# Four-layer graph network: where the relation counts, a zero fill and two index lists are handled

**Profile.** One profiled execution on the slowest core, in us unless ns is written; L12 is line 12 of the kernel. 1 busy time (PEld: TensorE's weight loads), 2 busy tenths in 40 slices (PEclk: granted clock), 3 DMA queues, 4 the chain that ended last, 5 costly groups with the idle time before them and its releaser, 6 DMA issues. The chain is left out here.

```text
span 6336.6 us, 84284 instructions
## 1 busy us (share of the span) xinstructions
PE 3965.5 (63%) x16962; PEld 2615.5 (41%) x16962; DVE 3891.3 (61%) x12524; ACT 1969.8 (31%) x4351; POOL 3033.6 (48%) x2764
## 2 busy tenths in 40 slices
PE   0577733332699974589644457778564777777740
PEld 0355532221377763544444346667321333333320
DVE  7566657774488854644444446666596666666656
ACT  0454522322122221255444432222363222222210
POOL 0656626666666500000355548888402565666630
PEclk9788865555799998999766779998897888888875
DMA  6466646654445546867555557777694111111139
GB/s 216 118 137 141 142 128 192 186 178 141 112 127 139 144 164 206 276 227 228 195 175 176 170 154 131 130 131 130 176 371 160 24 31 32 35 38 38 39 130 376
DMA packets 972277, 957.72 MB, mean 151 GB/s; under 512 B 208975, under 2 KB 659295, under 8 KB 971855
## 3 DMA queue, kind: packets, MB, share of 16 engines
q1 hardware_dynamic: 676703, 615.07, 33.4%
q0 software_dynamic: 131904, 146.31, 11.5%
q10 hardware_dynamic: 163376, 193.25, 8.6%
HBM read 547.91 MB, written 440.47 MB: 156 GB/s over the span
## 5 line engine op out<-in xcount | busy, mean ns | idle before, releaser
L709 POOL DMA_INDIRECT at_first_table<-n_h,n_first_edge x784 | 805.4, 1027 | 1497.3 <-ACT n_h L277 904.2
L2481 PE MATMUL e_m<-e_by_rel,rel_w 128*128 128x512 f32 x1568 | 767.5, 646 | 5.1 <-issue 5.1
L2395 DVE SCALAR_TENSOR_TENSOR e_by_rel<-e_y,e_part_t 128x512 f32<-128x512 f32 x784 | 477.1, 681 | 388.4 <-DMA sum_high_table<-e_res,e_target 320.0
L701 POOL DMA_INDIRECT e_xs<-x_table,e_idx x392 | 377.5, 963 | 435.6 <-DMA e_idx<-idx_table 299.7
L709 POOL DMA_INDIRECT rel_sum_table<-e_res,e_again x392 | 395.6, 1009 | 388.1 <-DMA e_again<-row_tab_table 251.7
L701 POOL DMA_INDIRECT e_x<-x,e_idx x392 | 404.0, 1031 | 337.0 <-DMA e_idx<-idx_table 160.8
L701 POOL DMA_INDIRECT e_hs<-h_table,e_idx x392 | 420.1, 1072 | 221.5 <-issue 116.3
L987 PE MATMUL n_m<-n_mean,n_pick 128*128 128x129 f32 x784 | 204.7, 442 | 453.3 <-DVE n_pick L1052 274.7
L2481 PEld LDWEIGHTS e_m<-e_by_rel,rel_w 128*128 128x128 f32 x1568 | 323.3, 212 | 382.8 <-issue 382.8
L987 PEld LDWEIGHTS n_m<-n_mean,n_pick 128*128 128x128 f32 x784 | 175.6, 329 | 482.3 <-DVE n_pick L1052 290.1
L1955 PE MATMUL n_o<-w_center_cat,n_h2t 128*128 128x128 f32 x784 | 173.3, 390 | 320.5 <-ACT n_h2t L1922 269.0
(11 more groups left out here) (373 smaller groups left out, 10161.4 us busy)
## 6 DMA issues: line engine op xcount, KB each, us to landing
x_table<-n_x ACTq DMA_DIRECT2D x294, 256.0 KB
n_x<-x_table SPq DMA_DIRECT2D x294, 256.0 KB
e_hd<-at_first_table SPq DMA_DIRECT2D x196, 256.0 KB
e_keep<-col_tab_table SPq DMA_DIRECT2D x294, 128.0 KB
mean_runs_table<-e_packed SPq DMA_DIRECT2D x196, 130.0 KB
n_mean<-mean_runs_table SPq DMA_DIRECT2D x392, 65.0 KB
at_first_table<-prep_zero ACTq DMA_DIRECT2D x1, 25088.0 KB
e_edge<-edge128T SPq DMA_DIRECT2D x98, 256.0 KB
```

The lines of the kernel that those rows point to most:

```text
L701: pool.indirect_dma_start(out=tile[:, t, :], out_offset=None, in_=table, in_offset=bass.IndirectOffsetOnAxis(ap=idx[:, col + t:col + t + 1 ...
L709: pool.indirect_dma_start(out=table, out_offset=bass.IndirectOffsetOnAxis(ap=idx[:, t:t + 1], axis=0), in_=tile[:, t, :], in_offset=None, ...
L2395: ins = dve.scalar_tensor_tensor(at(by_rel, u - 5)[:, r, :], flat(ps_y), float(r), at(part_t, u - 5)[:, :], ALU.is_equal, ALU.mult)
L2481: ins = pe.matmul(flat(at(ps_m, u - 6)), k.rel_w[:, r, :], at(by_rel, u - 6)[:, r, :], start=(r == 0), stop=(r == RELS - 1))
```

**Old kernel.**

- time (median of 3): 6305.19 us
- the profiled execution's own time: 6339.22 us
- its span: 6336.6 us
- mean granted TensorE clock: 0.809 of full speed
- busy share of the span: PE, DVE, ACT, POOL: 63%, 61%, 31%, 48%
- DMA: 957.72 MB, mean 151 GB/s
- VectorE's last list operation in prepare: at 142.71 us
- first normalization on VectorE in mean_edges: at 159.62 us
- window 0 to 100 us: DMA share, GB/s: 0.85, 299
- window 1800 to 2200 us (attention_edges): PE busy: 98 to 99 of each 100 us
- window 2800 to 3000 us (feed_forward): PE, DVE busy: 100, 42 of each 100 us
- window 5500 to 5600 us (relation_edges): PE, DVE, POOL busy; clock: 75.4, 66.9, 61.2 us; 0.83

**Reference program.**

```python
h = relu(layernorm(x))
x = x + mean_layer(h, edge_attr_128, src, dst)        # segment mean of [h[src], e] @ W1 + b1
h = relu(layernorm(x))
x = x + attention_layer(h, src, dst)                  # segment softmax, batchnorm, feed-forward, batchnorm
h = relu(layernorm(x))
x = x + gated_layer(h, edge_attr_32, src, dst)        # segment sum of (h@Wn)[src] * (e@We)
h = relu(layernorm(x))
for r in range(8):                                    # relation layer
    mask = (edge_type == r)
    sums = segment_sum((h @ weight[r])[src] * mask, dst)
    counts = segment_sum(mask, dst)
    out += where(counts > 0, sums / max(counts, 1), 0)
x = x + out + bias
```

**Modification.** Six edits, each shown in its core:

1. Prepare no longer computes `inv_rel`. The same VectorE operations run in feed_forward, a few after each step's own work, with five hand-overs to TensorE for transposes. The result stays in SBUF (`k.inv_rel`), and so does the list of scatter rows (`k.scat_placed`). `row_tab` has six lists, not eight.
2. The zero fill of `at_first` is issued after two small ones, and its wait moves from the end of prepare to the first scatter of mean_nodes.
3. In attention_edges the loads of `hd`, `keep`, `row` and `group_keep` move from SyncE to ScalarE, and the zero fill of `rel_sum` from the 36 draining bodies on SyncE to the 98 live bodies on ScalarE. SyncE keeps only the placing of `packed`.
4. In relation_edges `idx` is loaded once; `row` and `again` are no longer loaded; SyncE keeps `kind` and `keep`.
5. `run_steps` becomes `each_step` for all engines of feed_forward, SyncE of second_norm_nodes, and SyncE and GpSimd of relation_edges.
6. SyncE reads two start registers per step, not four, where it places runs.

```diff
@@ prepare, scalar: the fill
-            act.dma_start(whole(scratch["at_first"], S), zero[:, :].unsqueeze(1).broadcast_to([P, S, ROWS])
-                         ).then_inc(zeroed, 16)
             for table in (scratch["sum"], scratch["sum_high"]):
                 act.dma_start(table[size.rows:size.rows + ROWS, :]..., k.zero[:, :]).then_inc(zeroed, 16)
-            act.wait_ge(zeroed, 3 * 16)
+            act.dma_start(whole(scratch["at_first"], S), k.zero[:, :].unsqueeze(1).broadcast_to([P, S, ROWS])
+                         ).then_inc(k.filled, 16)
+            act.wait_ge(zeroed, 2 * 16)
@@ prepare, vector: moved to feed_forward
-            for r in range(RELS):
-                done(dve.tensor_scalar(work[:, :], raw[:, 3, :], float(r), None, ALU.is_equal))
-                done(dve.tensor_tensor_scan(counts[:, r, :], work[:, :], none[:, :], 0.0, ALU.add, ALU.add))
-                done(dve.tensor_copy(totals[:, 0, r:r + 1], counts[:, r, ROWS - 1:ROWS]))
...
-            for r in range(RELS):
-                done(dve.tensor_scalar(counts[:, r, :], counts[:, r, :], carry[:, 0, r:r + 1], None, ALU.add))
...
-            done(dve.reciprocal(inv_rel[:, :], inv_rel[:, :]))
@@ mean_nodes, gpsimd
+            pool.wait_ge(k.filled, 16)
@@ attention_edges, sync
-            for n in range(STEPS + 6):
-                i = n
-                if i < S:
...
-                    sp.dma_start(at(hd, i)[:, :, :], in_order(scratch["at_first"], i)).then_inc(at(hd_in, i), 16)
...
-                if n >= S:
-                    for part in range((n - S) * 3, min((n - S) * 3 + 3, S)):
-                        sp.dma_start(rows_of(scratch["rel_sum"], part), zero[:, :]).then_inc(zeroed, 16)
...
+            for w in range(S):
+                begins = starts_of(nc, k, w, 0, HALVES)
+                sp.wait_ge(packed_ready, w + 1)
+                for h in range(HALVES):
+                    if w or h:
+                        sp.wait_ge(placed, (w * HALVES + h) * 16)
+                    sp.dma_start(run_rows(scratch["att_runs"], begins[h], HALVES), ...).then_inc(placed, 16)
@@ attention_edges, scalar
+            def load_dst(i):
+                if i >= 4:
+                    act.wait_ge(hd_turned, i - 3)
+                act.dma_start(at(hd, i)[:, :, :], in_order(scratch["at_first"], i)).then_inc(at(hd_in, i), 16)
+                if i >= 4:
+                    act.wait_ge(hdt_ready, i - 3)
+                act.dma_start(at(keep, i)[:, :], keep_values_of(scratch, i)).then_inc(at(keep_in, i), 16)
+            load_dst(0)
+            load_dst(1)
...
+                if n + 2 < S:
+                    load_dst(n + 2)
...
+                if n < S:
+                    act.dma_start(rows_of(scratch["rel_sum"], n), k.zero[:, :]).then_inc(zeroed, 16)
+            act.wait_ge(zeroed, S * 16)
@@ feed_forward, vector: the moved operations, by step
+        COUNT_AT, SUMS_AT, ENDS_AT, BACKS_AT, INV_AT, TURN_AT = 2, 20, 26, 68, 74, 92
...
+                r, rest = divmod(i - COUNT_AT, 2)
+                if rest == 0 and 0 <= r < RELS:
+                    count_of(r)
...
+                r, part = divmod(i - ENDS_AT, 5)
+                if 0 <= r < RELS:
+                    ends_of(r, part)
...
+                r, part = divmod(i - INV_AT, 2)
+                if 0 <= r < RELS:
+                    inverse_of(r, part)
...
+                    dve.tensor_copy(k.inv_rel[:, :, t], ps_a[:, t, 0:S])
...
+                relation_step(i)
+            each_step(body, S, 2)
@@ relation_edges, sync
-                    sp.dma_start(at(idx, u)[:, :], idx_of(scratch, i)).then_inc(at(idx_in, u), 16)
...
-                    sp.dma_start(at(row, u - 1)[:, :], row_values_of(scratch, j)).then_inc(at(row_in, u - 1), 16)
...
-                    sp.dma_start(at(again, u - 13)[:, :], row_values_of(scratch, j)).then_inc(at(again_in, u - 13), 16)
-            run_steps(sp, body, S, 13, 20)
+            sp.dma_start(idx[:, :, :], scratch["idx"].rearrange("p (s c) -> p s c", s=S)).then_inc(idx_in, 16)
...
+            each_step(body, S, 7)
@@ relation_edges, gpsimd
-                    gather(pool, at(xs, u), scratch["x3"], at(idx, u), 0, at(xs_in, u))
+                    gather(pool, at(xs, u), scratch["x3"], idx[:, i, :], 0, at(xs_in, u))
...
-                    pool.wait_ge(at(again_in, u - 11), moved(j, u - 11))
                     pool.wait_ge(res_ready, j + 1)
                     pool.sem_inc(pool_turn, 1)
-                    scatter(pool, scratch["rel_sum"], at(res, u - 11), at(again, u - 11), size.rows - 1,
+                    scatter(pool, scratch["rel_sum"], at(res, u - 11), k.scat_placed[:, j, :], size.rows - 1,
                             at(scattered, u - 11))
-            run_steps(pool, body, S, 11, 16)
+            pool.wait_ge(idx_in, 16)
+            each_step(body, S, 11)
@@ relation_edges, vector
-                    dve.wait_ge(at(row_in, u - 1), moved(j, u - 1))
-                    norm.scale_of(dve, j, u - 1, part_ready, at(row, u - 1)[:, INV_REL * TILES:(INV_REL + 1) * TILES].bitcast(F32))
+                    norm.scale_of(dve, j, u - 1, part_ready, 
+                                  k.inv_rel[:, bass.ds(j, 1), :].rearrange("p a t -> p (a t)"))
```

More of the change, by code:

```diff
@@ L35 @@
 RUN_COLS = D + 2
-SCAT_PLACED, INV_DEG, INV_REL, LAST_SLOT, FIRST_EDGE, DST, RUN_SLOT, TAIL = range(8)
-LISTS = 8
+INV_DEG, LAST_SLOT, FIRST_EDGE, DST, RUN_SLOT, TAIL = range(6)
+LISTS = 6
 GROUP = 14
@@ L330, in __init__ @@
         self.local = tile("local", [P, size.steps, TILES])
-        self.starts = tile("starts", [1, size.steps, 2 * TILES], I32)
+        self.starts = tile("starts", [1, size.steps, HALVES + TILES], I32)
         self.last_start = size.rows
+        self.zero = tile("zero", [P, ROWS])
+        self.filled = nc.alloc_semaphore("filled")
+        self.scat_placed = tile("scat_placed", [P, size.steps, TILES], I32)
+        self.inv_rel = tile("inv_rel", [P, size.steps, TILES])
         self.bn_stats1 = tile("bn_stats1", [D, size.steps, 6])
@@ L345, in build @@
         attention_nodes(nc, size, scratch, k)
-        feed_forward(nc, size, scratch, k)
+        feed_forward(nc, size, a, scratch, k)
         second_norm_nodes(nc, size, scratch, k)
@@ L362, in prepare @@
         chain = ph.sem("chain")
-        rel_sums_ready = ph.sem("rel_sums_ready")
-        flipped = ph.sem("flipped")
+        lasts_ready, lasts_turned, fronts_ready, fronts_turned = (ph.sem(n) for n in (
+            "lasts_ready", "lasts_turned", "fronts_ready", "fronts_turned"))
+        lists_ready, lists_turned = ph.sem("lists_ready"), ph.sem("lists_turned")
+        sum_ready, products_done = ph.sem("sum_ready"), ph.sem("products_done")
         tables_done = ph.sem("tables_done")
@@ L516, in _ @@
             pe.wait_ge(consts, 11)
[L518 to L529, removed]
+            pe.wait_ge(lasts_ready, 1)
+            pe.transpose(ps_a[0:32, 1, 0:S], totals[:, 0, :], k.ident[0:S, 0:S])
+            pe.transpose(ps_a[0:32, 2, 0:S], totals[:, 1, :], k.ident[0:S, 0:S]).then_inc(lasts_turned, 1)
+            pe.wait_ge(fronts_ready, 1)
+            pe.transpose(ps_b[0:S, 0, 0:32], carried[:, 0, 0:S], k.ident[0:32, 0:32])
+            pe.transpose(ps_b[0:S, 1, 0:32], carried[:, 1, 0:S], k.ident[0:32, 0:32]).then_inc(fronts_turned, 1)
+            pe.wait_ge(lists_ready, 1)
             for t in range(TILES):
@@ L622, in _ @@
             dve.sem_inc(search_made, 1)
-            dve.tensor_scalar(starts_tab[:, 0:TILES], runs[:, ::P], -1.0, None, ALU.add)
+            dve.tensor_scalar(starts_tab[:, 0:HALVES], runs[:, ::HALF], -1.0, None, ALU.add)
             for h in range(HALVES):
@@ L681, in _ @@
                                               ALU.max, runs_ahead[:, t:t + 1]))
[L682 to L683 removed]
+            dve.tensor_copy(starts_tab[:, HALVES:HALVES + TILES], runs_ahead[:, :])
+            dve.wait_ge(lists_turned, 1)
             for t in range(TILES):
[L685 removed]
+                for n, ps in ((INV_DEG, ps_a), (LAST_SLOT, ps_e), (FIRST_EDGE, ps_c),
                               (RUN_SLOT, ps_f), (TAIL, ps_g)):
@@ L1112, in attention_edges @@
         placed = ph.sem("placed")
-        zero, zero_ready = ph.sb("zero", [P, ROWS]), ph.sem("zero_ready")
         zeroed = ph.sem("zeroed")
@@ L1213, in _ @@
+            for w in range(S):
+                begins = starts_of(nc, k, w, 0, HALVES)
+                sp.wait_ge(packed_ready, w + 1)
+                for h in range(HALVES):
+                    if w or h:
+                        sp.wait_ge(placed, (w * HALVES + h) * 16)
+                    sp.dma_start(run_rows(scratch["att_runs"], begins[h], HALVES),
+                                 at(packed, w)[:, HALVES * h:HALVES * h + HALVES, :]).then_inc(placed, 16)
             sp.wait_ge(placed, HALVES * 16 * S)
-            sp.wait_ge(zeroed, S * 16)
@@ L1233, in done @@
                 dve.wait_ge(chain, count[0])
```

(113 more changed lines are left out.)

143 lines of the change are left out of this document (67 added, 76 removed).

**Effect.** Faster: a run takes 3.1% less time than it did.

The kernel takes 6108.17 us (median of 4, 6099.0 to 6113.19) where the kernel before took 6304.38 us on the same chip. The ratio is 0.9688 (95% interval 0.9659 to 0.9716), faster by 3.1%, or about 196 us.

What follows compares the result with a forecast made beforehand. Limits: VectorE's dependent chain in prepare, ScalarE's wait for placed runs in the attention_edges drain, GpSimd's wait for `again` in relation_edges. Terms -63 - 45 - 80 + 8 = -180 us gave 6125 us, range 6010 to 6225.

Steps and rivals of the forecast that it cites:

- The relation rounds: Prepare: VectorE's dependent relation operations, 93 us, set its end; about 2 us stay, 91 us leave the path.
- the zero fill under mean_edges: Mean_edges: starts near 75 us, shares the DMA engines with the fill until about 100 us, giving 25 to 30 us back.
- The zero writes between the placements: Drain of attention_edges: without them on SyncE, a third to a half of ScalarE's 117.7 us wait goes: -45 us.
- GpSimd waits 198 us in 1000 for the `again` load: Relation_edges: load issued some 3 us after the result is there; about 125 us for the phase, 80 counted.
- The work moved to feed_forward: Feed_forward: 91 us of added VectorE work fits its idle time under TensorE; 8 us added for late evacuations and hand-overs.
- ScalarE as issuer of the target loads: Attention_edges, strongest way to the other side: loads each 3 us late give back about 290 us, time 6415 us.

Runs made afterwards that it cites:

- a second profile: The kernel before, unchanged, profiled once more on the other chip: 6331.07 us.

**Why the prediction was right, and which of its terms were mis-sized.**

The kernel went from 6304.38 to 6108.17 us, ratio 0.9688 (0.9659 to 0.9716). The forecast was 6125 us. The main cause is threefold, each part inside one phase: prepare got 77.5 us shorter (150.4 to 72.9 us) because VectorE's dependent relation rounds left the path; attention_edges 57 us (886.3 to 829.6) because its drain no longer waits for SyncE's program; relation_edges 70 us (1308.5 to 1238.4), of which 47 come back when GpSimd's scatters stand behind list loads again. The path of the forecast was this, but its terms missed in both directions, so that the total lies within 17 us is in part luck.

- *The relation rounds take 91 us off prepare, and the zero fill under mean_edges gives 25 to 30 back, net 63.* The rounds went, but prepare lost 77.5 us. Inside prepare about 14 us came back, for which the forecast had no term: VectorE now waits 8.52 us for a gather that the rounds used to hide, and 13.4 us instead of 7.6 pass from its last operation to the barrier. The give-back in mean_edges is neither shown nor excluded. Mean_edges and mean_nodes together took 1392.6 us before and 1392.9 after, although the first normalization comes 17.2 us after the barrier (72.9 to 90.09) and not 9.2. With the wait for the fill put back in prepare, that phase took 110.6 us, 37.7 more, and the kernel 6130.84 us, by its ratio 26 more, with about 26 us of uncertainty either way. By the medians, running the fill on thus costs some 12 us outside prepare.
- *The zero writes between the placements (SyncE's DMA writes of finished runs to `att_runs`) hold the drain of attention_edges; 45 us.* It was 57 us: the term was too small, and its cause only a part. The forecast let a third to a half of ScalarE's 117.7 us of waits for the placed runs go. All of them went, and ScalarE's waits for VectorE's carry took over about half (44.4 us before, 106.6 after). What held the drain was the length of SyncE's program, 6.36 us per body: 2.38 for two placements of which the second waits for the first, 1.46 to issue three zero writes, 0.46 to issue a row load, 1.7 to read four start registers, and small gaps. The other engines need 4.36 us per body, which is what it takes now. With the zero writes put back on SyncE alone, the phase took 860.5 us, 31 more, and the kernel 6135.64 us. With the row loads back alone it took 851.6 us, 22 more, mainly because SyncE then runs about five steps late and eleven placements are left at the end, not four. Both kernels pay 15 us for such an end, so the two don't add up to the 57. The change also reads two registers per step and not four; one takes about 0.26 us, so this is worth, as an estimate, 0.5 us in each of the 33 bodies with zero writes, up to 17 us. It was not run alone. DMA: Bandwidth & Descriptors of the Trainium skill (Queues, rings and completion order) says that SyncE and ScalarE each own one ring on each DMA engine and that descriptors are consumed in ring order. By that rule a placement could stand behind the bytes of the zero writes queued ahead of it. The trace does not show such a delay: before the placement at 2367.39 us the DMA engines were idle (a share of 0.05), and the second placement went out 1.98 us behind the first, as it does now without any writes (1.97).
- *GpSimd waits 198 us in 1000 for the `again` load, of which 80 us are to be had.* The phase lost 70 us, so the size was near. That the load comes some 3 us behind the result is borne out: from the result to the scatter 5.4 us passed before (4.7 in a second profile) and 1.4 pass now. A step took 13.0 us in the middle of that phase, not the 12.7 counted on. The price was mis-sized: with this load alone put back, GpSimd's wait for it was 216.7 us, but the phase took 1274.6 us, only 36 more, and the kernel 6140.78 us. With the loads of all three lists back it took 1285.3 us, 47 more. In both kernels the scatter came only about 3 us behind the result, not 5.4. Some 23 of the 70 us are not traced. SyncE's program written as a loop again, without the loads, left the phase at 1229.6 us and the kernel at 6096.95; the loop with the loads, and GpSimd's program as a loop, were not tried, so this stays open.
- *The work moved to feed_forward fits into VectorE's idle time; 8 us.* VectorE went from 145.3 to 228.4 us busy in that phase and the phase from 349.6 to 351.9 (3.6 us a step, where the forecast read 3.4), under a TensorE that is busy for 340 us in both. The term was right in kind; 2.3 us in size.
- *ScalarE as issuer of the target loads could cost 290 us.* It did not happen: from the barrier to the last gather attention_edges takes 632 us before (637 in a second profile) and 639 after.

The forecast had no term for second_norm_nodes, which went from 688.5 us (691.1 in a second profile of the kernel before) to 676.3. Only SyncE's program changed there, and as a loop again the phase took 680.2 us, within the 676 to 682 us of all the changed kernels. Its 12 us are measured and not explained. The Trainium skill, Runtime: NRT & Kernel Launch (Instruction fetch mechanics), says that a taken branch to a target outside the prefetched pages breaks the sequential prefetch of instructions, "one reason" why kernels prefer full unrolling. On SyncE no run here shows a cost of the loop.

**What to carry to other kernels.**

Before list building or a fill is made faster, ask in which phase its engine idles: 83 us of VectorE work went under a TensorE-bound phase for 2.3 us. A wait's total is not its price: a wait of 217 us for a load was worth 36 us, because the next wait stood right behind it; only putting the load back alone shows its price. An engine that only issues DMAs can still be the slowest program of a phase: add up its issues, its register reads and the landings it waits for, and compare the sum with the body of the others (6.36 against 4.36 us here). If it runs late, the backlog is paid once more at the end.

**What the runs showed of the hardware.**

In the drain of the kernel before, one DMA issue on SyncE took 0.34 to 0.47 us, for 16, 128 and 256 KB alike. A read of start registers took 0.68 us for the load and about 0.26 us for each of the four values; with two values, right behind three 256 KB zero writes, the load alone took 1.32 us. A chain of 128 KB placements, each waiting for the one before, went out every 1.9 to 2.0 us.

A 25,088 KB fill from one SBUF tile, issued at 35.04 us in the kernel that waits for it, was through by 110.6 us, beside small transfers, with 304 GB/s over that prepare and 387 GB/s from 95 to 105 us, where it ran alone. Where the fill ran on, the first normalization of the next phase came 17.1 to 17.2 us after the barrier, in all five such kernels, and 9.1 to 9.4 us without it, in three; yet mean_edges and mean_nodes did not grow measurably. Mean_edges varied from 718.7 to 733.6 us between profiles in which its own program was the same, up to 755.8 us on another chip, which is as much as the effect looked for there.
